# A two-program kernel on eight cores: which program stands on the branch's near side, two loads ahead of the branch, and ten unused products on TensorE

## The chip, the cores and the metric

The kernel runs on the 8 cores of one Trainium2 chip. Each pair of cores works on one sequence of the batch. The metric is device time in microseconds, that of the slowest core.

## What is computed

The reference is a network of two layers on 4 sequences of 512 tokens by 256 features (2048 tokens in all for each weight). Each layer is a mixing block and a feed-forward block, each with a residual and a normalization. The change touches only the start of the first block, the projection to queries, keys, values and gates:

```python
qkvg = x @ Wqkvg.T + bqkvg
q, k, v, gate_raw = jnp.split(qkvg, 4, axis=-1)
q_feat = jax.nn.elu(q) + 1.0
k_feat = jax.nn.elu(k) + 1.0
deposit = k_feat * v
...
gate = jax.nn.sigmoid(gate_raw).reshape(b, n, H, HD).transpose(0, 2, 1, 3)
output = (wave_output * gate).transpose(0, 2, 1, 3).reshape(b, n, d)
return output @ Wout.T + bout
...
x = L0_attn_x
x = _layernorm(x + _L0_attn_ref(x, ...), axis=-1)
x = _layernorm(x + _L0_ffn_ref(x, ...), axis=-1)
x = _layernorm(x + _L1_attn_ref(x, ...), axis=-1)
x = _layernorm(x + _L1_ffn_ref(x, ...), axis=-1)
```

The last two blocks are a convolution with a selective scan, and a mixture of 8 experts of which each token uses two.

## The kernel before, in words

One instruction stream for all cores holds two programs. `FIRST` handles tokens 0 to 1279 and the experts' block; `SECOND` handles all 2048 columns of the first layer and the tokens from 1280 on in the second. In each pair the even core runs `FIRST` and the odd core `SECOND`. No data pass between cores.

`build_program` (before line 187) opens with a small block: SP loads `role`, one word that says which core of the pair this is (L192), and waits for it; GpSimd makes the identity `ident` and some constants (L197 to L202). Then every engine reads `role` (L217) and branches (L220). What `nc.If` holds comes directly behind the branch in each engine's instructions, here `FIRST`; this is the near side. What `nc.Else` holds, `SECOND`, is reached by a jump over it. At the end of the near side each engine has a second branch at L220, over the far side. Inside a program each stage is a block in which every engine has a list of its own, ordered by semaphores.

The first stage of either program is `wave_branch`. SP issues, in this order (L504 to L518): `xT`'s first chunk of 512 columns, the key and value part of the weights `wqkvg`, the bias `bq`, the query part and the gate part, six small tensors (L274 to L277), `xT`'s other three chunks, then `bout`, `wout` and the tokens. The bias is read as 128 partitions of 8 single elements.

The projection is done in eight units, (c, n): half c of the 256 features and chunk n of the columns. TensorE (L571, `products`) makes keys and values of a unit first, then queries and gates. Units 0 and 1 use the fp32 weights and `xT` as they are, each product in two passes. From unit 2 on weights and `xT` are split into a high and a low half in `wmoh_hi` and `wmoh_lo`, and three products of halves stand for one. ScalarE makes the high halves: of all the weights at L662, once both parts of the weights have landed, and of a chunk of `xT` at L679. GpSimd subtracts to get the low halves, L534 and L538. Unit 2 needs the low half of chunk 2.

For each unit ScalarE takes keys from PSUM with the exponential (L674) and the relu (L675), both with a bias from `bq`, then queries and gates (L688 to L690), the last with `bg_half`, half of the gates' bias (L659). VectorE joins them and multiplies (L720, L723), and from unit 2 on also makes the shift kernels. These go to DRAM and come back as `toep`, a load of 4 MB (L288, L290). The matrix products with `toep` (L611), the output projection (L643) and a normalization end the stage. `w_x_in`, a tile of 128 x 2 x 512, waits for the weights of the second layer, which are loaded in the next stage (L1722).

Of the kernel before, what the change touches and what calls it, by code (L numbers as in the profile page):

```python
# [6 lines left out]
F32 = mybir.dt.float32  # L7
# [3 lines left out]
ALU = mybir.AluOpType  # L11
# [3 lines left out]
P = 128  # L15
# [48 lines left out]
def build_program(nc, t, out):  # L64
# [6 lines left out]
    with top:  # L71
# [32 lines left out]
        role = tile(top, "role", [1, 1], I32)  # L104

# [99 lines left out]
        def layers(part):  # L205
            with ExitStack() as A:
                weights = ScanWeights(nc, t, A, tile, sem)
                outside = set(sems)
                xT = tile(A, "xT", [P, KC, SEQ])
# [8 lines left out]
        with nc.If(first_of_pair == 1):  # L218
            layers(FIRST)
        with nc.Else():  # L220
            layers(SECOND)


def layer0(nc, t, part, tile, sem, bank, ident, ones, half_pow, layer_norm, kpad, xT, x2_dram, weights):
    with ExitStack() as L:
# [7 lines left out]
        with ExitStack() as s:  # L233
            wave_branch(nc, t, part, s, tile, sem, bank, ident, ones, tok, xT, wmoh, simn, gate_sig, causal, ident_bf,
                        layer_norm, half_pow, ss, rs, kpad)
# [198 lines left out]
def wave_branch(nc, t, part, s, tile, sem, bank, ident, ones, tok, xT, wmoh, simn, gate_sig, causal, ident_bf, layer_norm,  # L434
                half_pow, ss, rs, kpad):
    wqkvg = tile(s, "wqkvg", [P, KC, 4 * D])
    wout = tile(s, "wout", [P, KC, D])
    bq = tile(s, "bq", [P, 4 * KC])
    bg_half = tile(s, "bg_half", [P, KC])
# [9 lines left out]
                  bq, bg_half, kpad, scratch)  # L449
    bq_in, wkv_in, wqg_in, wout_in, bout_in, bg_ready = (sem(n) for n in (  # L450
# [32 lines left out]

    def chunk_cols(n):
        return slice(n * CHUNK, (n + 1) * CHUNK)
# [8 lines left out]
    with nc.Block() as block:  # L494
        @block.sync
        def _(sp):
            def load_weights(kinds, loaded):
                at = slice(kinds.start * D, kinds.stop * D)
                sp.dma_start(wqkvg[:, :, at], t["WqkvgT"].rearrange("(k p) n -> p k n", p=P)[:, :, at])\
                  .then_inc(loaded, 16)  # L500

# [25 lines left out]
        def _(pool):  # L527
# [6 lines left out]
            pool.tensor_tensor(w_halves[1], wqkvg[:, :, :], w_halves[0].bitcast(F32), ALU.subtract).then_inc(lo_made, 1)  # L534
# [25 lines left out]
        def _(pe):  # L560
            def products(u, kinds, ready):
                c, n = units[u]
                at = slice(n * CHUNK, (n + 1) * CHUNK) if ready is kvp else q_cols(n)
                for kind in kinds:
                    m = kind * KC + c
                    if u < WHOLE:
                        parts = [(wqkvg, xT, k) for k in range(KC)]
                    else:
                        parts = [(w_halves[a], x_halves[b], k) for a, b in ((0, 0), (0, 1), (1, 0)) for k in range(KC)]
# [2965 lines left out]
```

## Time and profile before

| | us |
|---|---|
| median of three runs | 756.84 (755.83 to 794.49) |
| the profiled execution | 756.6 |
| its span, core 3 | 754.8 |
| spans of the odd cores 1, 3, 5, 7 | 754.6, 754.8, 750.3, 753.1 |
| spans of the even cores 0, 2, 4, 6 | 730.5, 727.3, 734.2, 732.5 |
| TensorE busy on core 3 | 646.8 (86%) |
| VectorE busy | 572.1 (76%) |
| ScalarE busy | 426.3 (56%) |
| GpSimd busy | 358.3 (47%) |

A span goes from the first to the last instruction of a core, branches and semaphores included. The busy shares are means over stages with different limits. Branches and semaphores don't count as busy, but the query by line lists them with a q behind the engine's name.

### The profile page before, as it was taken

How to read it: one execution, taken by the hardware profiler on the slowest of the kernel's cores; microseconds unless marked ns; L12 is line 12 of the kernel's file. 1: busy time of each engine (PE TensorE's matmuls, PEld its weight loads, DVE VectorE, ACT ScalarE, POOL GpSimd, SP SyncE). 2: the span in 40 equal slices, each digit the busy share in tenths (PEclk: the TensorE clock that was granted, in tenths of full speed). 3: DMA queues.
4: the chain of work that ended last, by engine and by line, in shares of the span. 5: the costliest groups of instructions: out<-in, count | busy, mean ns of one | idle time of the engine just before them, and what ended most of it. 6: DMA issues, size and time to landing. Idle time of an engine off the chain costs nothing. (4 is left out here: it accounts for less than half of the span.)

```text
span 754.8 us, 10762 instructions; the slowest of 8 cores (727.3 to 754.8 us)
## 1 busy us (share of the span) xinstructions
PE 646.8 (86%) x3768; PEld 467.3 (62%) x3768; DVE 572.1 (76%) x1079; ACT 426.3 (56%) x721; POOL 358.3 (47%) x236
## 2 busy tenths in 40 slices
PE   3969887999999979989998767956977959999986
PEld 1657576888888845658896343322422558887875
DVE  0796677876776757873674985997998669999995
ACT  1764324223322236643332568896988769999970
POOL 2430355203010000016661637775867849999991
PEclk9999997999999979999999876988986979999999
DMA  5515403000000000000001100000000031122121
GB/s 116 182 38 187 168 1 89 1 1 1 1 0 1 0 1 1 1 1 1 1 1 45 54 1 1 1 0 2 0 1 1 3 87 53 56 60 54 54 74 42
DMA packets 20899, 26.14 MB, mean 35 GB/s; under 512 B 5364, under 2 KB 16214, under 8 KB 20582
## 3 DMA queue, kind: packets, MB, share of 16 engines
q1 hardware_dynamic: 20838, 25.38, 11.4%
q8 instruction: 32, 0.52, 0.3%
q14 instruction: 29, 0.24, 0.1%
HBM read 23.71 MB, written 1.66 MB: 34 GB/s over the span
## 5 line engine op out<-in xcount | busy, mean ns | idle before, releaser
L2918 DVE TENSOR_TENSOR_SCAN h<-da,state,PS 128x384 f32<-128x384 f32 x128 | 116.4, 990 | 3.2 <-PE PS L2755 2.3
L1090 DVE SCALAR_TENSOR_TENSOR acc<-PS,rw,acc 128x192 f32<-128x192 f32 x192 | 70.8, 412 | 33.1 <-PE PS L1007 16.0
L912 POOL TENSOR_TENSOR wmoh_lo<-mix,wmoh_hi 128x1024 fp32r<-128x1024 f32 x16 | 38.6, 2416 | 102.9 <-ACT wmoh_hi L907 102.9
L2895 POOL TENSOR_TENSOR hc<-h,c_sb 128x768 f32<-128x768 f32 x43 | 78.3, 1842 | 11.1 <-DVE h L2918 10.5
L2755 PE MATMUL PS<-ident,tok 128*128 128x128 f32 x384 | 61.1, 285 | 9.7 <-DVE h L2918 6.3
L2291 POOL TENSOR_TENSOR dt<-dt,u 128x1024 f32<-128x1024 f32 x22 | 53.6, 2435 | 25.2 <-ACT dt L2507 22.2
L1007 PE MATMUL PS<-wmoh_hi,xhi 128*128 128x512 f32 x192 | 63.1, 410 | 2.7 <-POOL xlo L967 2.7
L2839 ACT ACTIVATE tok<-dtu,b_cols 128x512 f32<-128x512 f32 x96 | 62.0, 715 | 2.0 <-DVE dtu L2903 2.0
L967 POOL TENSOR_TENSOR xlo<-xT,xhi 128x256 fp32r<-128x256 f32 x16 | 11.8, 739 | 107.0 <-ACT xhi L1114 107.0
L1007 PE MATMUL PS<-wmoh_lo,xhi 128*128 128x512 f32 x192 | 61.5, 402 | 0.0
L1007 PE MATMUL PS<-wmoh_hi,xlo 128*128 128x512 f32 x192 | 61.0, 399 | 0.0
L2755 PEld LDWEIGHTS PS<-ident,tok 128*128 128x128 f32 x384 | 44.9, 145 | 21.4 <-DVE h L2918 14.5
L2511 ACT ACTIVATE PS<-dt,a_neg 128x1024 f32<-128x1024 f32 x53 | 57.9, 1107 | 0.1
L2846 ACT ACTIVATE da<-dt,a_neg 128x1536 f32<-128x1536 f32 x32 | 50.4, 1575 | 3.8 <-PEq L2226 3.0
L1114 ACT ACTIVATE xhi<-xT 128x256 fp32r<-128x256 f32 x16 | 6.6, 417 | 65.3 <-PE PS L1007 64.8
L1007 PEld LDWEIGHTS PS<-wmoh_lo,xhi 128*128 128x128 f32 x192 | 37.2, 194 | 8.9
L1007 PEld LDWEIGHTS PS<-wmoh_hi,xlo 128*128 128x128 f32 x192 | 36.8, 192 | 8.7
L1007 PEld LDWEIGHTS PS<-wmoh_hi,xhi 128*128 128x128 f32 x192 | 35.8, 193 | 10.3 <-POOL xlo L967 3.1
L2644 DVE TENSOR_TENSOR h<-PS,u 128x1024 f32<-128x1024 f32 x27 | 32.7, 1217 | 10.3 <-ACT PS L2511 10.1
L2895 POOL TENSOR_TENSOR kept<-h,c_sb 128x768 f32<-128x768 f32 x21 | 38.8, 1848 | 0.4 <-PE PS L2774 0.3
L1434 PE MATMUL PS<-wo_hi,wmoh_hi 128*128 128x256 f32 x128 | 36.2, 283 | 3.0 <-DVE tok L1475 2.2
L1124 ACT ACTIVATE acc<-PS,rw 128x192 f32<-128x192 f32 x64 | 23.2, 419 | 26.3 <-PE PS L1007 19.5
(313 smaller groups left out, 1732.7 us busy)
## 6 DMA issues: line engine op xcount, KB each, us to landing
c_sb<-bc_rows SPq DMA_DIRECT2D x32, 192.0 KB, 3.0
toep<-kernel_rows SPq DMA_DIRECT2D x1, 4096.0 KB, 17.3
scratch<-in_Wmoh SPq DMA_DIRECT2D x2, 1536.0 KB, 7.9
xT<-in_xT SPq DMA_DIRECT2D x4, 512.0 KB, 7.5
tok<-in_x SPq DMA_DIRECT2D x1, 2048.0 KB, 12.8
wo_in<-in_Wo SPq DMA_DIRECT2D x1, 1024.0 KB, 6.0
w_x_in<-in_W_in SPq DMA_DIRECT2D x2, 512.0 KB, 5.4
dt<-in_W_dt SPq DMA_DIRECT2D x1, 1024.0 KB, 5.3
```

The lines of the kernel that those rows point to most:

```text
L912: pool.tensor_tensor(mix_lo[u % 4][:, :, 0:width], mix[:, u % 2, :, 0:width], mix_hi[u % 4][:, :, 0:width].bitcast(F32), ALU.subtract).the ...
L1007: last = pe.matmul(bank(j), x[:, i % 2, k, :], wmoh[part][:, k, j * CHUNK:(j + 1) * CHUNK], start=(q == 0), stop=(q == len(passes) - 1))
L1090: op = dve.scalar_tensor_tensor(acc[:, i % 2, e % 4, :], expert(e), rw[:, i, e:e + 1], acc[:, i % 2, e % 4, :], ALU.mult, ALU.add)
L1434: last = pe.matmul(output_of(pairs[a].start + j), x[u % 4][:, k, j * P:(j + 1) * P], wo[half][:, 4 * h + k, :], start=(h == 0 and alone an ...
L2291: pool.tensor_tensor(product(w, k), product(w, k), u[:, :, cols(w, k)], ALU.mult).then_inc(wr_p, 1)
L2511: act.activation(exp_of(w, k), dt[:, :, cols(w, k)], ACT.Exp, scale=a_neg[:, n:n + 1]).then_inc(ex_d, 1)
L2644: dve.tensor_tensor(product(w, k), exp_of(w, k), u[:, :, cols(w, k)], ALU.mult).then_inc(wr_d, 1)
L2755: op = pe.transpose(fill_bank(x)[:, c * P:(c + 1) * P], bt_at[s_ % 2][:, c, m * P:(m + 1) * P], ident[:, :])
L2839: act.activation(bt_at[s_ % 2][:, c, :], turned(q)[:, c, :], ACT.Copy, scale=b_cols[:, quarters[q][0] // P + c, n:n + 1]).then_inc(pd, 1)
L2846: act.activation(da[:, s_ % 2, :, 0:quarters[q][1]], dt[:, :, span(q)], ACT.Exp, scale=a_neg[:, n:n + 1])\
L2895: pool.tensor_tensor(hc_at[p % 3][:, :, 0:width], h[:, s_ % 2, 2 * j:2 * j + 2, 0:width], c_sb[:, s_ % 3, 0:width].unsqueeze(1).broadcast_ ...
L2918: dve.tensor_tensor_scan(h[:, s_ % 2, m, 0:width], da[:, s_ % 2, m, 0:width], fill_bank(("b", s_, m))[:, 0:width], first, ALU.mult, ALU.ad ...
```

## The change

It swaps the sides: `nc.If` now holds `SECOND`, the odd cores' program, and `nc.Else` holds `FIRST`. `xT` and `w_x_in` become tiles of the whole kernel, and SP issues two loads between that of `role` and the wait for it: `xT`'s first chunk, and the key and value weights into `w_x_in`, which is free until the next stage. The first stage then reads keys and values from `w_x_in` and queries and gates from a tile of their own, `wqg`, so ScalarE's split and GpSimd's subtraction are two instructions each in place of one.

The bias is read as 8 rows of 128 elements. TensorE transposes them into bank 7 behind the first key and value product, and ScalarE copies the result to `bq` and halves the gates' part. Bank 7 is also unit 1's gate bank, so TensorE waits for `bg_ready` at unit 1. Before the wait for the first weights TensorE makes ten products of the identity with itself, into bank 6, which nobody reads.

```diff
@@ build_program, first block
                 sp.dma_start(role[:, :], t["role"]).then_inc(role_in, 16)
+                sp.dma_start(xT[:, :, 0:CHUNK], t["xT"].rearrange("(k p) n -> p k n", p=P)[:, :, 0:CHUNK])\
+                  .then_inc(sem("xT_loaded0"), 16)
+                sp.dma_start(w_x_in[:, :, :], t["WqkvgT"].rearrange("(k p) n -> p k n", p=P)[:, :, D:3 * D])\
+                  .then_inc(sem("wkv_loaded"), 16)
                 sp.wait_ge(role_in, 16)
...
-        with nc.If(first_of_pair == 1):
+        with nc.If(first_of_pair == 0):
+            layers(SECOND)
+        with nc.Else():
             layers(FIRST)
-        with nc.Else():
-            layers(SECOND)
@@ wave_branch
-    wqkvg = tile(s, "wqkvg", [P, KC, 4 * D])
+    wqg = tile(s, "wqg", [P, KC, 2 * D])
...
+    bq_rows = tile(s, "bq_rows", [4 * KC, P])
...
@@ sync
-            load_xT(0)
-            load_weights(range(1, 3), wkv_in)
-            with nc.allow_non_contiguous_dma(reason="a bias, once"):
-                sp.dma_start(bq[:, :], t["bqkvg"].rearrange("(m p) -> p m", p=P)).then_inc(bq_in, 16)
-            load_weights(range(0, 1), wqg_in)
-            load_weights(range(3, 4), wqg_in)
+            for i, kind in enumerate((0, 3)):
+                sp.dma_start(wqg[:, :, i * D:(i + 1) * D],
+                             t["WqkvgT"].rearrange("(k p) n -> p k n", p=P)[:, :, kind * D:(kind + 1) * D]).then_inc(wqg_in, 16)
+                if kind == 0:
+                    sp.dma_start(bq_rows[:, :], t["bqkvg"].rearrange("(m p) -> m p", p=P)).then_inc(bq_in, 16)
@@ gpsimd
-            pool.tensor_tensor(w_halves[1], wqkvg[:, :, :], w_halves[0].bitcast(F32), ALU.subtract).then_inc(lo_made, 1)
+            pool.tensor_tensor(w_halves[1][:, :, D:3 * D], wkv[:, :, :], w_halves[0][:, :, D:3 * D].bitcast(F32), ALU.subtract)
+            pool.tensor_tensor(qg_of(w_halves[1]), wqg_kinds, qg_of(w_halves[0]).bitcast(F32), ALU.subtract).then_inc(lo_made, 1)
@@ tensor
+            for _ in range(10):
+                pe.matmul(bank(6)[:, 0:P], ident[:, :], ident[:, :], start=True, stop=True)
             pe.wait_ge(wkv_in, 16)
...
                 products(u, (1, 2), kvp)
+                if u == 0:
+                    pe.wait_ge(bq_in, 16)
+                    pe.transpose(bank(7)[:, 0:4 * KC], bq_rows[:, :], ident[0:4 * KC, 0:4 * KC]).then_inc(bq_turned, 1)
+                if u == 1:
+                    pe.wait_ge(bg_ready, 1)
@@ scalar
-            act.wait_ge(bq_in, 16)
-            act.mul(bg_half[:, :], bq[:, 3 * KC:4 * KC], 0.5).then_inc(bg_ready, 1)
             act.wait_ge(wkv_in, 16)
+            act.activation(w_halves[0][:, :, D:3 * D], wkv[:, :, :], ACT.Copy)
             act.wait_ge(wqg_in, 2 * 16)
-            act.activation(w_halves[0], wqkvg[:, :, :], ACT.Copy).then_inc(hi_made, 1)
+            act.activation(qg_of(w_halves[0]), wqg_kinds, ACT.Copy).then_inc(hi_made, 1)
+            act.wait_ge(bq_turned, 1)
+            act.activation(bq[:, :], bank(7)[:, 0:4 * KC], ACT.Copy).then_inc(bq_kept, 1)
+            act.mul(bg_half[:, :], bank(7)[:, 3 * KC:4 * KC], 0.5).then_inc(bg_ready, 1)
+            act.wait_ge(bq_kept, 1)
@@ vector
-            dve.wait_ge(bq_in, 16)
+            dve.wait_ge(bq_kept, 1)
```

How this moves the instructions: first TensorE, from the branch that ends the near side to unit 2 of the odd program, before (`wqkvg` are the fp32 weights, `wmoh_hi` and `wmoh_lo` the halves):

```order
L220 UNCONDITIONAL_BRANCH
L559 UNCONDITIONAL_BRANCH
L571 MATMUL PS<-xT,wqkvg 128x512 x16
L571 MATMUL PS<-wmoh_hi 128x512 x2
L571 MATMUL PS<-wmoh_lo,wmoh_hi 128x512 x2
```

and TensorE from the branch on the role to unit 1 of the odd program, now:

```order
L225 COMPARE_AND_BRANCH
L570 UNCONDITIONAL_BRANCH
L588 MATMUL PS<-ident 128x128 x10
L583 MATMUL PS<-xT,w_x_in 128x512 x4
L600 MATMUL PS<-ident,bq_rows 128x8
L583 MATMUL PS<-xT,wqg 128x512 x4
```

The odd program's first rows now stand directly behind the branch on the role; ten products of the identity are ahead of them, and the transpose of the bias is between the key and value products and those of queries and gates of unit 0.

Then SP, from the start of the odd program to `xT`'s other chunks, before:

```order
L495 UNCONDITIONAL_BRANCH
L504 DMA xT<-in_xT 128x2x512
L499 DMA wqkvg<-in_WqkvgT 128x2x512
L510 DMA bq<-in_bqkvg 128x8x1
L499 DMA wqkvg<-in_WqkvgT 128x2x256 x2
L274 DMA freq<-in_wave_frequency 16x1
```

and SP from the load of the role to the same place, now:

```order
L194 DMA role<-in_role 1x1
L195 DMA xT<-in_xT 128x2x512
L197 DMA w_x_in<-in_WqkvgT 128x2x512
L189 UNCONDITIONAL_BRANCH
L222 TENSOR_LOAD role
L222 ISA x2
L225 COMPARE_AND_BRANCH
L511 UNCONDITIONAL_BRANCH
L519 DMA wqg<-in_WqkvgT 128x2x256
L522 DMA bq_rows<-in_bqkvg 8x128
L519 DMA wqg<-in_WqkvgT 128x2x256
L279 DMA freq<-in_wave_frequency 16x1
```

Two transfers have moved ahead of the branch, and the bias, which stood ahead of the query and gate weights, now stands between them. Last, ScalarE at the start of the odd program, before:

```order
L659 ACT_TABLE_LOAD
L659 ACTIVATE bg_half<-bq 128x2
L662 ACTIVATE wmoh_hi<-wqkvg 128x2048
L674 ACTIVATE scratch<-PS,bq 128x512
L675 ACTIVATE scratch<-PS,bq 128x512
```

and now:

```order
L678 ACT_TABLE_LOAD
L678 ACTIVATE wmoh_hi<-w_x_in 128x2x512
L680 ACTIVATE wmoh_hi<-wqg 128x2x2x256
L682 ACTIVATE bq<-PS 128x8
L683 ACTIVATE bg_half<-PS 128x2
L696 ACTIVATE scratch<-PS,bq 128x512
```

The halves of the bias moved behind the split of the weights, and there are four instructions ahead of the first exponential (L696) where there were two.

## Rows read from the trace of the kernel before

**Rows 1.** The page: the first of the lines of the chain that ended last.

```profile
DVE h L2918 5%; PE PS L2755 3%; PE PS L2774 2%; POOL hc L2895 1%; PE PS L3043 1%; PE PS L3008 1%; PE PS L2782 0%; POOL kept L2895 0%; PE PS L3030 0%; PE PS L2746 0%; ACT tok L2839 0%; ACT dtu L2858 0%; DVE tok L160 0%; POOL ln_rstd L154 0%; DVE dtu L2903 0%
```

**Rows 2.** The cores: time from first to last instruction, mean granted clock.

```profile
core 0: 730.5 us, clock 0.927
...
core 3: 754.8 us, clock 0.930
...
core 5: 750.3 us, clock 0.934
```

**Rows 3.** Line L220, the branch, on cores 3, 0 and 2, in this order.

```profile
L220 PEldq COMPARE_BRANCH  x1: 3870/3870/3870, 3.0 to 3.0; - x1
...
L220 PEldq COMPARE_BRANCH  x2: 90/2617/5144, 3.0 to 725.4; - x2
...
L220 PEldq COMPARE_BRANCH  x2: 90/1905/3720, 3.0 to 723.6; - x2
```

**Rows 4.** Timeline, end of core 3: start, us, engine, line, operation.

```profile
747.87 4.27 SPq L3112 DMA_DIRECT2D out<-tok  x3
```

**Rows 5.** Timeline, start of core 3; in brackets the idle time before.

```profile
0.73 0.34 SPq L192 DMA_DIRECT2D role<-in_role  x1
...
3.69 0.43 SPq L504 DMA_DIRECT2D xT<-in_xT  x1
4.16 1.77 SPq L499 DMA_DIRECT2D wqkvg<-in_WqkvgT  x1
5.96 0.54 POOL L295 IOTA ti<- 16x512 int32 x1 [4.25 <-issue]
...
12.95 16.36 PE L571 MATMUL PS<-xT,wqkvg 128*128 128x512 f32 x32 [12.95 <-DMA wqkvg<-in_WqkvgT]
13.35 1.45 SPq L504 DMA_DIRECT2D xT<-in_xT  x3
13.57 0.20 ACT L659 ACTIVATE bg_half<-bq 128x2 f32<-128x2 f32 x1 [6.22 <-DMA bq<-in_bqkvg]
...
15.07 1.91 ACT L662 ACTIVATE wmoh_hi<-wqkvg 128x2048 fp32r<-128x2048 f32 x1 [1.29 <-DMA wqkvg<-in_WqkvgT]
...
19.05 0.69 ACT L674 ACTIVATE scratch<-PS,bq 128x512 f32<-128x512 f32 x1 [2.06 <-PE PS L571]
...
22.73 2.36 POOL L538 TENSOR_TENSOR wmoh_lo<-xT,wmoh_hi 128x1024 fp32r<-128x1024 f32 x1 [1.06 <-ACT wmoh_hi L679]
...
28.75 1.04 PE L571 MATMUL PS<-wmoh_hi 128*128 128x512 f32 x2
```

**Rows 6.** Timeline, start of core 0.

```profile
2.88 1.28 ACT L659 ACT_TABLE_LOAD   x1 [2.88 <-PEq L187]
...
3.21 0.42 SPq L504 DMA_DIRECT2D xT<-in_xT  x1
...
9.94 11.31 PE L571 MATMUL PS<-xT,wqkvg 128*128 128x512 f32 x19 [9.94 <-DMA wqkvg<-in_WqkvgT]
```

**Rows 7.** Timeline of core 3, weight loads of TensorE alone.

```profile
16.52 0.34 PEld L571 LDWEIGHTS PS<-xT,wqkvg 128*128 128x128 f32 x1 [0.52 <-issue]
17.37 0.34 PEld L571 LDWEIGHTS PS<-xT,wqkvg 128*128 128x128 f32 x1 [0.52 <-issue]
...
18.42 0.19 PEld L571 LDWEIGHTS PS<-xT,wqkvg 128*128 128x128 f32 x1 [0.24 <-issue]
18.85 0.19 PEld L571 LDWEIGHTS PS<-xT,wqkvg 128*128 128x128 f32 x1 [0.24 <-issue]
```

**Rows 8.** Core 3, TensorE: windows (granted clock is PEclk), then two restarts.

```profile
13.00:17.90 4.90, 4.90 (x6) 1.00 0.63 108
...
51.90:55.20 3.30, 3.30 (x8) 0.50 0.49 108
...
42.03 0.70 PE L571 MATMUL PS<-wmoh_hi 128*128 128x512 f32 x2 [1.79 <-DVE scratch L723]
...
51.84 1.16 PE L571 MATMUL PS<-wmoh_hi 128*128 128x512 f32 x2 [4.10 <-DVE scratch L723]
```

More of the change, by code:

```diff
@@ L104, in build_program @@
         role = tile(top, "role", [1, 1], I32)
+        xT = tile(top, "xT", [P, KC, SEQ])
+        w_x_in = tile(top, "w_x_in", [P, KC, INNER])
         def layer_norm(name, s, tok, xT=None, groups=None, tr_bank=6, times=1):
@@ L206, in layers @@
             with ExitStack() as A:
-                weights = ScanWeights(nc, t, A, tile, sem)
+                weights = ScanWeights(nc, t, A, tile, sem, w_x_in)
                 outside = set(sems)
-                xT = tile(A, "xT", [P, KC, SEQ])
                 layer0(nc, t, part, tile, sem, bank, ident, ones, half_pow, layer_norm, kpad, xT, x2_dram,
@@ L234, in layer0 @@
             wave_branch(nc, t, part, s, tile, sem, bank, ident, ones, tok, xT, wmoh, simn, gate_sig, causal, ident_bf,
-                        layer_norm, half_pow, ss, rs, kpad)
+                        layer_norm, half_pow, ss, rs, kpad, weights.w_x_in)
         with ExitStack() as s:
@@ L449, in wave_branch @@
                   bq, bg_half, kpad, scratch)
+    bq_turned, bq_kept = sem("bq_turned"), sem("bq_kept")
     bq_in, wkv_in, wqg_in, wout_in, bout_in, bg_ready = (sem(n) for n in (
@@ L482, in wave_branch, with qg_of, of_kind @@
     hi_made, lo_made = sem("wave_hi_ready"), sem("wave_lo_ready")
+    wqg_kinds = wqg[:, :, :].rearrange("p k (i n) -> p k i n", i=2)
+    def qg_of(half):
+        return half.rearrange("p k (i n) -> p k i n", i=4)[:, :, 0:4:3, :]
+    def of_kind(kind, c):
+        side, i = (wkv, kind - 1) if kind in (1, 2) else (wqg, kind // 3)
+        return side[:, :, i * D + c * P:i * D + (c + 1) * P]
     def chunk_cols(n):
@@ L496, in _ @@
         def _(sp):
[L497 to L500, printed above, removed]
             def load_xT(n):
@@ L566, in products @@
                     if u < WHOLE:
-                        parts = [(wqkvg, xT, k) for k in range(KC)]
+                        parts = [(of_kind(kind, c), xT, k) for k in range(KC)]
                     else:
-                        parts = [(w_halves[a], x_halves[b], k) for a, b in ((0, 0), (0, 1), (1, 0)) for k in range(KC)]
+                        parts = [(w_halves[a][:, :, m * P:(m + 1) * P], x_halves[b], k)
+                                 for a, b in ((0, 0), (0, 1), (1, 0)) for k in range(KC)]
                     for j, (w, x, k) in enumerate(parts):
-                        last = pe.matmul(bank(4 * (u % 2) + kind)[:, 0:at.stop - at.start], w[:, k, m * P:(m + 1) * P],
+                        last = pe.matmul(bank(4 * (u % 2) + kind)[:, 0:at.stop - at.start], w[:, k, :],
                                          x[:, k, at], start=(j == 0), stop=(j == len(parts) - 1))
                 last.then_inc(ready, 1)
+            for _ in range(10):
+                pe.matmul(bank(6)[:, 0:P], ident[:, :], ident[:, :], start=True, stop=True)
             pe.wait_ge(wkv_in, 16)
@@ L1686, with __init__ @@
 class ScanWeights:
-    def __init__(self, nc, t, s, tile, sem):
+    def __init__(self, nc, t, s, tile, sem, w_x_in):
         self.nc, self.t = nc, t
-        self.w_x_in = tile(s, "w_x_in", [P, KC, INNER])
+        self.w_x_in = w_x_in
         self.w_x = tile(s, "w_x", [P, KI, 2 * STATE])
```

2 lines of the change are left out of this document (1 added, 1 removed).

## The prediction

> **What bounds the kernel now.** The page comes first. Its chain runs through the scan of the second layer and its products [rows 1], over 600 us behind the lines that are changed. So nothing in the change makes the bound itself faster. All it can do is let the whole program of the slowest core begin earlier or end later. Then the cores: the odd ones are the slow ones, 754.8 us on core 3, and an even one has 24 us less [rows 2]. The time is the slowest core's, so only the odd program counts, and some microseconds more on an even core cost nothing. Cores 3 and 5 run the same program and still differ by 4.5 us. I keep that as the size of what such a program can gain or lose by chance.
>
> The branch itself comes next. On core 3, where the odd program stands on the far side, TensorE's branch lasts 3.870 us, at 3.0 us of the span. On cores 0 and 2, whose program stands on the near side, the first one costs next to nothing, but there is a second one behind the program, over the other side's code: 5.144 us on core 0, from 725.4, and 3.720 us on core 2, from 723.6 [rows 3]. Core 0's 725.4 + 5.1 is 730.5, the end of its span [rows 2, 3]. Core 3 has no such branch: its last stores are issued at 747.87 + 4.27 = 752.1, and the span ends 2.7 us later [rows 2, 4].
>
> Then the first microseconds of core 3 in the timeline [rows 5]. SP issues role at 0.73, xT at 3.69 and the key/value weights at 4.16, an issue that takes 1.77 us. GpSimd begins only at 5.96, after an idle of 4.25. TensorE's first product waits for the weights until 12.95. ScalarE's first exponential (L674), which starts the chain of features on ScalarE and VectorE, waits for TensorE until 19.05. TensorE leaves the first two units at 28.75. Core 0, on the near side, has ScalarE at work at 2.88, issues xT at 3.21 and starts its products at 9.94 [rows 6]. So the far side costs core 3 some 3 us at the start, and the near side costs core 0 four to five at the end.
>
> **The change part by part.** *The branch turned over.* At the start of an odd core this takes away the far jump; at its end it adds one. The price of the new one is that of cores 0 and 2, 3.7 to 5.1 us, and their mean is 4.4 [rows 3]. I take 4.5 (3.7 to 5.4, a few tenths over the longer one, as TensorE has to come to it first). What else ends the program stands in the same order as before. Even cores get the opposite. They have 24 us to spare.
>
> The Trainium skill says of this, on its page Runtime: NRT & Kernel Launch, section Instruction fetch mechanics, that a taken branch whose target isn't in the small window of instructions already fetched stalls until a DMA has brought it. By that rule the near side is not free, it pays at its end instead of its start, which is what the second branch of cores 0 and 2 shows; a reading by which the near side is simply shorter would make the time 4.5 us less than my sum.
>
> *The two loads ahead of the branch.* SP's queue is now role, xT chunk 0, w_x_in, the wait. They are issued right behind role's issue, at 0.73 + 0.34 = 1.07, where core 3 issued the first at 3.69. From that issue to the first product it was 9.94 - 3.21 = 6.7 us on core 0 and 12.95 - 3.69 = 9.3 us on core 3 [rows 5, 6]. The long one belongs to the stalled issue of 1.77 us, beside the far jump, which an odd core no longer has. So I take 6.7: the weights are there at 7.8. The bias used to travel in 1024 pieces of 4 bytes behind these loads; now it comes as 8 rows of 512 bytes after the branch. I take 0.1 for that, so 7.7 (7.1 to 10.4). SP leaves the first block as before, since role landed before 2.9 and the two issues of some 0.45 us end at about 2.0; a few tenths at most.
>
> *Ten products of the identity.* They run on TensorE from its entry at about 3.1. Of two passes each, and with 128 columns where a pass of 512 takes 0.85 us at the slow rate (16.52 to 17.37) and 0.43 at the fast one (18.42 to 18.85) [rows 7], they are 20 x 0.213 = 4.3 us at the slow rate and 2.1 at the fast one. They end at about 7.4, so the weights, at 7.7, are what TensorE waits for. Core 3's first products went at the slow rate for 5 us, from 12.94 to about 18. The view of windows gives a granted clock of 1.00 there, but the spacing is that of 1.2 GHz, as at 51.9 to 55.2, where the granted clock is 0.50 [rows 7, 8]. The eight passes of the first key/value product, which ScalarE waits for, took 19.05 - 12.95 = 6.1 us and at the fast rate would be 8 x 0.43 + 0.1 = 3.5. So the products of the identity buy 2.6 us if the clock is up by 7.7 and stays up. After an idle of 1.79 us at 42.03 TensorE came back at the fast rate, after 4.10 us at 51.84 at the slow one [rows 8]; a gap of 0.3 us is on the safe side. If the clock does not rise, they buy nothing: 0 to 2.6, and I take 2.6.
>
> *The bias turned by TensorE.* Behind the first key/value product stands one small transpose, then two ScalarE operations that read bank 7. Neither is in the trace; the nearest row is the 0.20 us of bg_half [rows 5]. So the transpose is 0.3 on TensorE's path (0 to 0.5), and ScalarE needs two times 0.2 and a wait on itself, 0.6 in all. ScalarE's conversion of the weights, 1.91 us in one, is now two halves of 0.95. The second waits for the query/gate weights, which on core 3 came 15.07 - 12.95 = 2.1 us behind the first product [rows 5]: 9.8, done at 10.8. That stands beside TensorE's 7.7 + 3.5 = 11.2 and costs nothing; without that cover each microsecond costs one. First exponential: 11.2 + 0.3 + 0.6 = 12.1, against 19.05: 7.0 us earlier. TensorE reaches unit 2 after 32 x 0.43 = 13.7 us and the transpose: 7.7 + 13.7 + 0.3 = 21.7 against 28.75: 7.0 us earlier also.
>
> *What is late next.* SP issues nine transfers behind the branch before the next xT chunk. At 0.47 us each that is 3.2 + 4.2 = 7.4; at core 3's pace (3.69 to 13.35 for eleven) it is 11.1. With 6.7 to land, chunk 1 is there between 14.1 and 17.8, and TensorE wants it at 14.9. So 0 to 2.9 is given back; I take 0, because the pace of core 3 was that of the far jump. GpSimd's low half of chunk 2 starts at 22.73 and takes 2.36, so it is ready at 25.1, 3.6 us before TensorE reads it [rows 5]. This chain hangs on loads and on ScalarE, and moves by about 6: the slack shrinks to some 2.5. The two halves of GpSimd's subtraction add up to the one of before. The Toeplitz load and all that follows depends on VectorE's chain, which moves with the first exponential.
>
> *Sum*, against the profiled execution's own time of 756.6 (span 754.8 and 1.8 around it): 4.4 for the earlier and quicker loads beyond the clock's 2.6, together 7.0, off; 4.5 for the jump on. 756.6 - 7.0 + 4.5 = 754.1. The median of the three runs, 756.84, is 0.2 above that execution, so the forecast is 754.3, a span of 752.3.
>
> **The rivals.** *The start is not as early as it looks (slower).* A megabyte of loads is now in flight while every engine crosses the branch, and whatever instructions it fetches there come by the same DMA engines. On core 3 the issue of the weights took 1.77 us and the loads 9.3 instead of 6.7. If this happens to the loads issued at 1.07, the weights are there at 10.4, after a gap of 3.0 us in which the clock may or may not fall: the start is 4.4 us earlier, or 1.8. With a jump of 5.4 the time is 756.6 - 4.4 + 5.4 = 757.6, or 760.2; it decides from a head start below 4.5. For it: rows 5. Against it: those rows are of a far jump, and core 0 shows neither.
>
> *The last jump costs nothing that is timed.* TensorE has finished its work long before, and if the time ends with the stores, the gain stays whole: 754.3 - 4.5 = 749.8. Against it: on core 0 the span ends with this branch [rows 2, 3]. For it: the 1.8 us around the span may cover part.
>
> *The clock stays down.* Ten short products may not bring it up by 7.7: 754.3 + 2.6 = 756.9. Against it, core 3's five slow microseconds are about as long as the stretch from 3.1 to 7.7.
>
> *The head start is given back or doubled later.* The spread of 4.5 us between cores 3 and 5 shows that the same program loses or gains that much by how GpSimd, VectorE and TensorE's clock happen to fall. The worst of four cores is what is timed; with half of it either way, 752 to 756.5. That the odd program is not the one moved is excluded: the first rows of TensorE's new order are its.
>
> **How the numbers follow.** The forecast has 0.50; late loads 0.15; no price for the last jump 0.13; clock down 0.10; shifts later on 0.12, half to each side. The range of 750.0 to 758.5 leaves out the worst of the late loads and the best of the free jump, under 2 in 10 together. What a measurement of this kernel can tell from no change is about 2%, 15 us. No case here comes near that. So within 2% has 0.95; faster 0.03, should the worst of four cores fall well in the scan; slower 0.02.
>
> **What would show it right or wrong.** In the profile after, on core 3: the first product with w_x_in at 7.7 and passes 0.43 apart from the start; the first exponential at about 12; unit 2 at about 22; no wait of TensorE for xT chunk 1; a branch of 3.7 to 5.4 us on TensorE behind the last barrier, and even cores whose span ends about 3 us behind their stores. A first product at 10 or later, or passes of 0.85, would make the step of loads or of clock wrong. An odd core without the last branch, or an end of the work (the last store's issue, now 752.1) that is not 7 us earlier though unit 2 was, would make the sum wrong.

## The result and the profile after

The changed kernel takes 759.46 us in the median of 19 runs (756.48 to 772.66), the kernel before 756.53 on the same chips (19 runs, 754.78 to 794.49). The ratio is 1.0035 [1.0024, 1.0046]: within 2%, and some 2.7 us slower. Forecast were 754.3 us and a range of 750.0 to 758.5, so the prediction is wrong, in its sign too. In some executions of most kernels here, and in all of e1_swap_only and e13 to e15, one die or both had a granted clock of 0.90 or less and the time was some 8 to 50 us longer; executions and cores without this are called undisturbed below, and of those four kernels only undisturbed cores and differences within one execution are used.

The profiled execution took 759.63 us. The view of cores, to be read beside [rows 2]:

```profile
core 0: 731.6 us, clock 0.924
core 1: 752.3 us, clock 0.930
...
core 3: 752.3 us, clock 0.930
...
core 5: 755.7 us, clock 0.925
...
core 7: 750.7 us, clock 0.931
```

The longest span is 0.9 us longer than before (754.8), the time 3.0 us. So two microseconds of the loss lie outside the spans: 759.6 - 755.7 = 3.9 where it was 1.8. All undisturbed executions say the same as this one: the mean of the longest span went from 754.4 to 755.1, and what is outside from 1.8 to 3.7. Next the branch, now line L225, on cores 0, 3 and 5 (ns min/median/max, then first and last start), which answers to [rows 3]:

```profile
L225 PEldq COMPARE_BRANCH  x1: 7130/7130/7130, 3.1 to 3.1; - x1
...
L225 PEldq COMPARE_BRANCH  x2: 90/1788/3487, 3.2 to 748.8; - x2
...
L225 PEldq COMPARE_BRANCH  x2: 90/1918/3747, 3.2 to 752.0; - x2
```

The odd cores pay 0.09 us at the start and 3.5 to 4.2 at the end. The even core 0 pays 7.1 at the start, where the odd ones paid 3.9 to 4.3 before; a megabyte of loads is in flight now. Now the start of core 3 in the timeline, for [rows 5]:

```profile
1.15 0.42 SPq L195 DMA_DIRECT2D xT<-in_xT  x1
1.62 0.45 SPq L197 DMA_DIRECT2D w_x_in<-in_WqkvgT  x1
...
3.30 4.63 PE L588 MATMUL PS<-ident 128*128 128x128 f32 x20 [3.30 <-PEq L189]
...
9.48 5.12 PE L583 MATMUL PS<-xT,w_x_in 128*128 128x512 f32 x8 [1.55 <-DMA w_x_in<-in_WqkvgT]
...
11.35 0.34 PEld L583 LDWEIGHTS PS<-xT,w_x_in 128*128 128x128 f32 x1 [0.52 <-issue]
12.20 0.28 PEld L583 LDWEIGHTS PS<-xT,w_x_in 128*128 128x128 f32 x1 [0.52 <-issue]
...
12.73 0.19 PEld L583 LDWEIGHTS PS<-xT,w_x_in 128*128 128x128 f32 x1 [0.24 <-issue]
13.16 0.19 PEld L583 LDWEIGHTS PS<-xT,w_x_in 128*128 128x128 f32 x1 [0.24 <-issue]
...
15.01 0.69 ACT L696 ACTIVATE scratch<-PS,bq 128x512 f32<-128x512 f32 x1
```

and of core 5, TensorE and ScalarE:

```profile
3.30 4.32 PE L588 MATMUL PS<-ident 128*128 128x128 f32 x20 [3.30 <-PEq L189]
7.46 3.60 PE L583 MATMUL PS<-xT,w_x_in 128*128 128x512 f32 x8
...
12.02 0.69 ACT L696 ACTIVATE scratch<-PS,bq 128x512 f32<-128x512 f32 x1
```

On core 5 the weights are there as the ten products end, the eight passes take 3.6 us, and the first exponential stands at 12.02: the forecast (7.7, 3.5, 12.1) almost to the row. On core 3 the same loads come two microseconds later. There is a gap of 1.55 us, the passes come 0.85 apart again (11.35 to 12.20) until about 12.7 and 0.43 after it (12.73 to 13.16), and the eight take 5.1. TensorE waits for xT's chunk 1 on no odd core, and reaches unit 2 at 21.1 to 24.7.

What comes behind the start is best read in one table. Each entry is the mean of the odd cores in its kernel's profiled execution; "outside" is the time less the longest span, a mean over all executions.

| kernel | first product | first exponential | Toeplitz load | last store | last branch | span | outside |
|---|---|---|---|---|---|---|---|
| before | 12.6 | 18.5 | 50.9 | 750.2 | none | 753.2 | 1.8 |
| after | 8.5 | 13.2 | 47.5 | 745.3 | 3.8 | 752.7 | 3.7 |
| e1 swap only | 10.4 | 16.7 | 50.7 | 750.3 | 3.7 | 757.6 | 1.9 |
| e2 no swap | 13.5 | 17.8 | 50.1 | 748.4 | none | 751.4 | 2.1 |
| e3 no products | 9.3 | 15.8 | 49.8 | 748.5 | 3.5 | 755.7 | 2.1 |
| e4 near, clearing early | 9.2 | 14.6 | 46.9 | 744.3 | 4.0 | 752.0 | 3.8 |
| e5 nothing on the far side | 8.3 | 13.5 | 47.5 | 745.3 | 0.3 | 749.2 | 1.7 |
| e6 six products | 8.2 | 13.2 | 47.1 | 746.2 | 4.0 | 753.8 | 2.2 |
| e7 sixteen products | 9.4 | 13.4 | 47.4 | 746.5 | 4.1 | 754.2 | 2.1 |
| e8 far, clearing early, ten | 13.0 | 18.7 | 49.2 | 747.3 | none | 750.3 | 2.0 |
| e9 before, clearing early | 12.1 | 18.1 | 49.4 | 746.8 | none | 749.8 | 1.8 |
| e10 as e8, sixteen | 12.7 | 16.8 | 47.3 | 743.2 | none | 746.2 | 2.3 |
| e11 far, loads ahead, none | 9.6 | 15.9 | 46.7 | 745.1 | none | 748.1 | 2.0 |
| e12 as e8, none | 12.2 | 18.7 | 49.3 | 744.0 | none | 747.0 | 2.0 |

(The last stores and spans of e1, e4 and e11 are those of cores 1, 3, 7, of 1, 5, 7 and of 3, 5, 7.) In the changed kernel the head start is 5.3 us at the first exponential, 3.4 when the Toeplitz load is issued and 4.9 at the last store. On the slowest core it is less: before, the last of the four stores was issued at 751.8 (core 3), now at 748.3 (core 5), 3.5 us earlier. From there to the end of the span it was 3.0 us and is 7.4. So the two profiled executions differ by -3.5 + 4.4 + 2.1 = +3.0 us. The end of core 5, and below it what moved in its last 10.7 us by queue (packets, MB, share of 16 engines):

```profile
744.19 4.60 SPq L3134 DMA_DIRECT2D out<-tok  x3
...
q14 instruction: 5, 0.04, 1.2%
q8 instruction: 1, 0.02, 0.8%
```

Core 3 of the kernel before moves no instructions from 747 on; there the only queue is that of the stores. Now two bursts of instruction packets, five and four of them, follow the branch: on core 3 they start 0.9 to 1.4 us and 4.3 to 4.6 us behind the branch's start, the second burst 0.8 to 1.1 us behind the end of the span.

Of the 1.9 us that are lost by the Toeplitz load, the larger part stands on VectorE and GpSimd. Core 3, VectorE, then GpSimd, then TensorE:

```profile
39.70 0.69 DVE L766 SCALAR_TENSOR_TENSOR qg<-scratch,qf 128x512 f32<-128x512 f32 x1 [0.50 <-issue]
...
40.83 4.10 DVE L385 COPY fcx<-fc 16x256 f32<-16x256 f32 x1
...
46.80 0.48 DVE L396 TENSOR_SCALAR toep<-toep,sm 16x512 f32<-16x512 f32 x1
...
40.64 2.40 POOL L549 TENSOR_TENSOR wmoh_lo<-xT,wmoh_hi 128x1024 fp32r<-128x1024 f32 x1 [5.21 <-ACT wmoh_hi L701]
42.98 1.81 POOL L551 MEMSET dpad<- 128x2048 f32 x1
...
49.49 1.19 PE L583 MATMUL PS<-wmoh_hi 128*128 128x512 f32 x2 [5.83 <-DVE scratch L745]
```

and the same in the kernel before:

```profile
44.47 0.28 DVE L380 COPY fcx<-fc 16x256 f32<-16x256 f32 x1
...
46.62 3.01 DVE L391 TENSOR_SCALAR toep<-toep,sm 16x512 f32<-16x512 f32 x1
...
44.69 2.92 POOL L538 TENSOR_TENSOR wmoh_lo<-xT,wmoh_hi 128x1024 fp32r<-128x1024 f32 x1 [5.20 <-ACT wmoh_hi L679]
47.55 1.80 POOL L540 MEMSET dpad<- 128x2048 f32 x1
```

Before, the copy of `fcx` began 0.22 us ahead of GpSimd's subtraction and took 0.28; what was held was the later step on `toep`, 3.01 us, until the clearing of `dpad` ended. Now the copy begins 0.19 us behind the subtraction and is held through subtraction and clearing, 4.10; the later step takes 0.48. That is 3.8 lost and 2.5 won, 1.3 net, beside an idle of 0.50 us ahead of L766 that the kernel before doesn't have there. TensorE waits 5.83 us for this chain where it waited 4.10 [rows 8], and comes back with passes of the slow rate, as before.

On the other odd cores it is the same (4.1 us), but for core 5, where the small step just ahead of the copy is held for 4.11 instead. Core 5 loses more on the way: 35.4 us from first exponential to Toeplitz load, where cores 1, 3 and 7 need 34.0 and the kernel before 32.3 to 32.7. On core 5 ScalarE waits 2.14 us for a chunk of xT ahead of 15.43, and two steps of VectorE, L733 at 15.91 and L742 at 21.15, take 3.78 and 2.72 us where on core 1 they take 1.56 and 0.69.

### The profile page after: what moved, and what is told of

Same layout as the page of the kernel before. It is cut to its first block and busy times, and to the rows that moved or that the text cites. A ratio compares the mean times of both kernels' runs of the same rounds, so it can differ in the third digit from the quotient of the medians.

```text
span 755.7 us, 10812 instructions; the slowest of 8 cores (729.4 to 755.7 us)
## 1 busy us (share of the span) xinstructions
PE 648.8 (86%) x3789; PEld 470.4 (62%) x3789; DVE 577.1 (76%) x1079; ACT 426.5 (56%) x723; POOL 357.6 (47%) x237
## 5 line engine op out<-in xcount | busy, mean ns | idle before, releaser
L2666 DVE TENSOR_TENSOR h<-PS,u 128x1024 f32<-128x1024 f32 x27 | 32.7, 1218 | 10.2 <-ACT PS L2533 10.0
```

The costliest lines, as they stand in the source:

```text
L2666: dve.tensor_tensor(product(w, k), exp_of(w, k), u[:, :, cols(w, k)], ALU.mult).then_inc(wr_d, 1)
```

## The experiments

**Which part costs, and which pays.** First the branch alone, and everything but the branch.

```diff
@@ e1_swap_only, from the kernel before
-        with nc.If(first_of_pair == 1):
-            layers(FIRST)
+        with nc.If(first_of_pair == 0):
+            layers(SECOND)
         with nc.Else():
-            layers(SECOND)
+            layers(FIRST)
@@ e2_no_swap, from the kernel after: the same the other way round
```

> The kernel before with nothing but the two sides of the branch turned over. Theory A (the near side pays at its end): the odd cores' first product comes at about 9.5 us instead of 12.6, their last store is issued about 3 us earlier (mean of before 750.2, so 747), and behind it comes a branch of 3.5 to 4.2 us on TensorE; the time lies 3.5 to 4.5 us above the longest span, where before it was 1.8. Time 2 to 3 us longer than before, ratio 1.003 to 1.004. Rival B (only what stands in the span counts, the 2 us outside are something else of the change): time 0.5 to 1 us longer, ratio about 1.001, 1.8 us above the span. Rival C (the last branch costs nothing): 3 us shorter, 0.996.

> The changed kernel with the odd program back on the far side. Theory (the far jump is slowed by the loads in flight, as on the even cores of the changed kernel): TensorE's first branch on odd cores lasts 5.7 to 7.1 us, the ten products of the identity stand behind it and end at 13 to 14.7, the first exponential comes at 17.5 to 19.5, no earlier than the 18.5 of before; no branch at the end, time 1.8 us above the span. Time like before, within 1.5 us, ratio 0.998 to 1.002, and some 2.5 us less than the changed kernel. Rival (the loads ahead pay by themselves on either side): first exponential at 13 to 14 and a time of 751, ratio 0.994.

e1: 771.48 us, with no undisturbed execution, so the ratio of 1.0212 tells nothing. In the profiled one cores 1, 3 and 7 were undisturbed and had spans of 757.2, 758.0 and 757.7, 3.5 us over their mean of before (754.6, 754.8, 753.1). Over all executions the undisturbed odd cores have a mean span of 756.0, before 752.3. Core 3, the branch, then VectorE:

```profile
L220 PEldq COMPARE_BRANCH  x2: 90/1928/3767, 3.0 to 754.2; - x2
...
41.51 0.69 DVE L744 SCALAR_TENSOR_TENSOR qg<-scratch,qf 128x512 f32<-128x512 f32 x1 [0.51 <-issue]
...
42.64 4.08 DVE L380 COPY fcx<-fc 16x256 f32<-16x256 f32 x1
```

The swap alone starts the products 2.2 us earlier, and by the Toeplitz load nothing of it is left (50.7 against 50.9). The idle of half a microsecond and the copy of 4.1 us come with the swap, without any other part of the change. At the end it adds its branch of 3.7. The last stores of these three cores are 0.9 us earlier than before (750.3 against 751.2), so the swap alone loses nearly the whole of its last jump. The time outside is 1.9 us, so theory A was wrong there: the near side alone doesn't bring the 3.7.

e2: 756.71 us, 0.9997 [0.9981, 1.0012]. Without the swap the rest wins nothing in time. Core 3, branch, then TensorE:

```profile
L225 PEldq COMPARE_BRANCH  x1: 5930/5930/5930, 3.1 to 3.1; - x1
...
9.12 4.21 PE L588 MATMUL PS<-ident 128*128 128x128 f32 x20 [9.12 <-issue]
13.16 3.60 PE L583 MATMUL PS<-xT,w_x_in 128*128 128x512 f32 x8
```

The far jump takes 5.4 to 6.7 us with the loads in flight, the products of the identity start at 9.1 only, and they now stand on the path: there is no wait for the weights when they end, and in e11, with the same loads and without the products, the first product starts at 9.6 already.

**How many products.** The count is 10 in the kernel after.

```diff
@@ e3_no_ident: no loop; e6_ident_6, e7_ident_16, e13_ident_9, e14_ident_11, e15_ident_13: that number
-            for _ in range(10):
+            for _ in range(16):
                 pe.matmul(bank(6)[:, 0:P], ident[:, :], ident[:, :], start=True, stop=True)
```

> The changed kernel without the ten products of the identity. Theory: the first product on odd cores comes as now (7.5 to 9.5), five to eight of the first passes take 0.85 us instead of 0.43, and from first product to first exponential it is 5.9 us (mean of before) instead of 4.7 (mean of the changed kernel): time 1.2 us longer than the changed kernel, ratio to before about 1.005. Rival (they buy the 2.6 of the prediction): 2.6 us longer, 1.007. Rival (what they buy is lost again at VectorE's wait for GpSimd): as the changed kernel, 1.0035.

> The changed kernel with 6 products of the identity in place of 10. What is asked: why the time lies 3.7 us above the longest span with the ten, but only 1.9 to 2.1 above it with none or with the branch alone turned over. Theory (where the code behind TensorE's last branch falls in what is fetched at once decides, and TensorE's code is shorter here by four products): 2.0 us above the span. Rival (a product ahead of the weights costs something at the end): 3 us or more. The clock: six slow products last 2.6 us and end at 5.9, so the slow passes are between none and all; first exponential between 13.2 (ten) and 15.8 (none).

> The changed kernel with 16 products of the identity. They end at about 3.3 + 16 x 0.43 = 10.1 us at the slow rate, or at 9.3 if the clock rises on the way; the first product of weights starts then (9.3 to 10.2 on all odd cores) and is fast from the first pass: first exponential at 14, 0.8 later than with ten, and none as late as 15. Above the span: 2.0 or 3.7 us, by where the code falls; if with 6, 10 and 16 it does not grow in order, it is a matter of position, not of the number of products.

e3: 761.71 us, 1.0066 [1.0040, 1.0092]. Core 3, TensorE, then ScalarE:

```profile
9.35 6.69 PE L583 MATMUL PS<-xT,w_x_in 128*128 128x512 f32 x8 [9.35 <-DMA w_x_in<-in_WqkvgT]
...
16.44 0.69 ACT L694 ACTIVATE scratch<-PS,bq 128x512 f32<-128x512 f32 x1
```

Without them the first eight passes take 6.7 us on core 3, and the mean first exponential is 15.8 against 13.2. Not all of these 2.6 us are the products': the weights came 0.9 us later in this execution (first product at 9.3 against 8.5). From first product to first exponential it is 6.5 us with none, 4.7 with ten and 4.0 with sixteen, so ten buy 1.8 us and sixteen 2.4, where the forecast gave ten 2.6. Six have the same mean exponential (13.2) and the time is 758.88, 1.0031 [1.0011, 1.0050]. Sixteen give 758.29, 1.0028 [1.0016, 1.0040]; their end at 9.6 leaves core 3 no gap, and its first eight passes are fast:

```profile
3.30 6.42 PE L588 MATMUL PS<-ident 128*128 128x128 f32 x32 [3.30 <-PEq L189]
9.55 3.60 PE L583 MATMUL PS<-xT,w_x_in 128*128 128x512 f32 x8
...
13.56 0.69 ACT L696 ACTIVATE scratch<-PS,bq 128x512 f32<-128x512 f32 x1
```

All four odd cores then have the exponential between 13.2 and 13.6 (after: 12.02 to 15.01). The length of the gap alone doesn't decide, though. Core 5 of e6 idles for 1.23 us between its six products and the weights, and its eight passes are fast all the same:

```profile
7.45 3.70 PE L583 MATMUL PS<-xT,w_x_in 128*128 128x512 f32 x8 [1.23 <-DMA w_x_in<-in_WqkvgT]
```

And something that nobody had in mind shows in the last column of the table: with 0, 6 or 16 products the time outside the spans is 2.1 to 2.2 us, with 10 it is 3.7. Three more counts went for this:

> The changed kernel with 9 products of the identity, one less. Theory (position of the code): the time above the longest span is a step function of the number of instructions, so it is 3.7 us here too if the step lies further off, or 2.1 if it lies between 9 and 10; what it can't be is something between. Rival (the number of products itself costs it): 3.3 to 3.5 us, and more with 11 and 13.

> The same with 11. Theory: 3.7 or 2.1 us above the longest span, nothing between. Rival: 4.0 us.

> The same with 13. Theory: 2.1 us above the longest span, as with 16. Rival: 4.7 us.

None of the three has an undisturbed execution (769.14, 770.53 and 768.42 us), but time less longest span is a difference within one execution: 2.3 to 2.5, 2.0 to 2.5 and 1.9 to 2.7. With ten it is 3.4 to 4.4. So it grows neither with the number nor in a step at it; of seven counts ten alone has it. It is there in e4 also (3.8), which keeps the ten on the near side, and not in e2 and e8 (2.1 and 2.0), where the ten stand on the far side. What it is worth in time is less clear: with six and sixteen it is 1.5 to 1.6 us smaller, but their longest spans are 1.4 and 1.1 us longer (756.5 and 756.1 against 755.1), and the times of undisturbed executions are 758.7 and 758.2 against 758.8.

**What stands behind the last branch.**

```diff
@@ e5_no_far, from the kernel after
         with nc.Else():
-            layers(FIRST)
+            with nc.Block() as block:
+                @block.sync
+                def _(sp):
+                    sp.wait_ge(sem("xT_loaded0"), 16)
+                    sp.wait_ge(sem("wkv_loaded"), 16)
```

It leaves out the whole program of the even cores, and with it half of the outputs.

> The changed kernel with nothing on the far side: the even cores leave their whole program out and only wait for the two loads, so half of the outputs is missing. The odd program is the same. Theory (the near side pays at the end for the jump over the far program's code): TensorE's last branch on odd cores falls from 3.5 to 4.2 us to some tenths, and from the issue of the last store to the end of the timed execution it takes 5 to 6 us, where the changed kernel took 11.3 and the kernel before 4.9. Time 6 us below the changed kernel by this alone, 751 to 754 with whatever the missing traffic of the even cores gives. Rival (the end is long for some other reason, semaphores or stores): still 9 us or more from the last store on.

754.75 us, 0.9973 [0.9957, 0.9989], 4.4 us under the kernel after (means of undisturbed executions 754.3 and 758.8). Core 3, its span, then its branch:

```profile
core 3: 749.3 us, clock 0.932
...
L225 PEldq COMPARE_BRANCH  x2: 90/204/319, 3.2 to 748.9; - x2
```

First exponential, Toeplitz load and last store are those of the kernel after. The branch falls from 3.8 to 0.3, and the time outside from 3.7 to 1.7, though the gain of 4.4 is less than the 6 that were expected. So the cost of the last branch hangs on the code that lies between near side and end, not on the branch as an instruction. For the time outside this is weaker, as e5 also leaves the even cores without work from 12 us on.

**The held copy.** The clearing of `dpad` needs nothing and can stand at GpSimd's start.

```diff
@@ e4_memset_early from the kernel after, e9_before_memset from the kernel before
+            pool.memset(dpad[:, :, :, :], 0.0).then_inc(dz, 1)
             pool.wait_ge(hi_made, 1)
...
-            pool.memset(dpad[:, :, :, :], 0.0).then_inc(dz, 1)
```

> The changed kernel with GpSimd's clearing of dpad (1.8 us) moved ahead of its first wait, where GpSimd is idle. Theory (VectorE's copy of fcx was held for 4.1 us by GpSimd's subtraction and this clearing, one behind the other): the copy ends 1.8 us earlier, TensorE's idle before unit 6 goes from 5.8 to about 4 us on core 3, the Toeplitz store is issued 1.8 us earlier: time 1.8 to 3.5 us shorter than the changed kernel, ratio to before 0.999 to 1.001. Rival (VectorE is held by the subtraction anyway, or a later wait takes the gain): no difference, 1.0035.

> The kernel before with nothing but the clearing of dpad moved into GpSimd's idle time. Theory (VectorE's last step of the shift kernels waits for GpSimd's subtraction and for this clearing: 3.0 us on core 3 for an operation of 0.4): from first exponential to the Toeplitz store 30.5 us instead of 32.5, and 2 us less in the end, 754.3, ratio 0.9973. Rival (a later wait takes it back): 1.000. Rival (VectorE's wait is for the subtraction alone, in this kernel it falls otherwise): 1 us, 0.9987.

e4: 758.35 us, 1.0014 [0.9993, 1.0035]. Core 1, VectorE, then GpSimd:

```profile
41.80 2.37 DVE L385 COPY fcx<-fc 16x256 f32<-16x256 f32 x1
...
5.89 1.79 POOL L543 MEMSET dpad<- 128x2048 f32 x1
...
41.62 2.41 POOL L550 TENSOR_TENSOR wmoh_lo<-xT,wmoh_hi 128x1024 fp32r<-128x1024 f32 x1 [5.22 <-ACT wmoh_hi L701]
```

The copy lasts as long as the one GpSimd instruction that is left: 2.4 instead of 4.1. From first exponential to Toeplitz load it is now 32.2 us, where cores 1, 3 and 7 of the kernel after took 34.0, so the clearing's part of the hold is worth about 1.8 us there. In the time of undisturbed executions 1.6 are left (757.2 against 758.8), a little less than the 1.8 to 3.5 expected. From the kernel before the same edit gives 753.86 us, 0.9965 [0.9945, 0.9985], close to the 754.3 expected: the one version with all outputs whose interval lies below 1. Its core 3, VectorE:

```profile
44.76 0.28 DVE L380 COPY fcx<-fc 16x256 f32<-16x256 f32 x1
44.97 2.85 DVE L382 TENSOR_TENSOR toep<-toep 16x512 f32<-16x512 f32 x1
...
49.11 0.47 DVE L391 TENSOR_SCALAR toep<-toep,sm 16x512 f32<-16x512 f32 x1
```

The last step takes 0.47 us where it took 3.01. On this core GpSimd's subtraction starts 0.07 us behind the copy and the step after the copy is held for 2.85; on the other three odd cores nothing is held, and they need 30.6 us from first exponential to Toeplitz load, two less than before.

**The far side with the rest of the change.**

```diff
@@ e8_far_memset, from the kernel after
-        with nc.If(first_of_pair == 0):
-            layers(SECOND)
+        with nc.If(first_of_pair == 1):
+            layers(FIRST)
...
-                sp.dma_start(xT[:, :, 0:CHUNK], t["xT"].rearrange("(k p) n -> p k n", p=P)[:, :, 0:CHUNK])\
-                  .then_inc(sem("xT_loaded0"), 16)
...
+            load_xT(0)
+            sp.dma_start(wkv[:, :, :], t["WqkvgT"].rearrange("(k p) n -> p k n", p=P)[:, :, D:3 * D]).then_inc(wkv_in, 16)
             for i, kind in enumerate((0, 3)):
...
+            pool.memset(dpad[:, :, :, :], 0.0).then_inc(dz, 1)
             pool.wait_ge(hi_made, 1)
@@ e10_far16_memset: e8 with 16 products; e12_far_noident_memset: e8 with none
@@ e11_far_ahead_noident: e8 with the loads left ahead of the branch, and no products
```

> The branch as before (odd program on the far side), all loads behind it as before, but the bias as 8 rows turned by TensorE, ten products of the identity in the wait for the weights, and the clearing of dpad moved into GpSimd's idle time. Theory: first product at 12.5 as before, fast from the first pass, first exponential at 17.0 instead of 18.5, the Toeplitz store 2 us earlier relative to it, no branch at the end and 1.8 us above the span: 3 us less than before, 753, ratio 0.996. Rival (bias and clock give nothing, only the clearing does): 2 us less, 0.9975. Rival (both are lost later): 1.000.

> As e8 (odd program far, loads behind the branch, bias turned, dpad cleared early), with 16 products of the identity. With ten, three of four odd cores were still slow when the weights came. Theory: 16 run from 7.1 to about 13, no gap is left ahead of the weights, all passes are fast: from first product to first exponential 4.1 to 4.4 us on all odd cores, first exponential 17.2 (e8: 18.7), time 752, 1.3 less than e8's undisturbed 753.3, ratio 0.9945. Rival (they end later than the weights and take back what the clock gives): as e8.

> Odd program far, the two loads ahead of the branch, bias turned, no products of the identity, dpad cleared early. Theory: TensorE's far jump lasts 5.4 to 6.7 us with the loads in flight and ends at 9 to 10; the first product comes there, not at 13.5, but with slow passes: first exponential at 15.8 to 16.5, 2.2 earlier than before; with the clearing 4 us less in all: 752.2, ratio 0.9947. Rival (ScalarE, VectorE and GpSimd reach their code so late that the query and gate weights, issued behind the branch, are what is late): first exponential at 17.5 or later, 753.5.

> As e8 without the products of the identity: the bias turned by TensorE and dpad cleared early alone, on the kernel before. Theory (the bias in 1024 single elements takes room among the loads; turned, it gives little): first product at 12.3, first exponential at 18.2 to 18.7, time 754 to 754.5, as e9; then the bias gives under 0.5 us. Rival: e8's 753.3, then the ten products gave nothing there.

e8: 754.17 us, 0.9991 [0.9937, 1.0045]. Behind the far jump the ten products on core 3 end 2.0 us before the weights come, and the mean exponential is no earlier than with none (18.7 both, e12), where 17.0 was expected. Here too the weights came later in the one trace than in the other: behind the first product it is 5.7 us with ten and 6.5 with none. With sixteen the gap is closed: on core 3 they run from 6.70 to 12.5, the product starts at 12.68 and needs 3.7 us, and the mean exponential is 16.8. e10 measured 758.51 us in the median of 14 runs (750.59 to 780.52), 0.9985 [0.9947, 1.0023]; e11 761.66, 0.9972 [0.9930, 1.0013]; e12 758.65 in 4 runs, no ratio. Their undisturbed executions have means of 752.2, 751.5 and 753.0 against 756.1 before, the lowest here, but these are only 7 of 14, 4 of 11 and 2 of 4. That any of them is the better kernel in the median is not shown. The undisturbed odd cores of all executions do say that the work itself got shorter: their mean span is 746.5 us in e10 and 746.9 in e11, against 752.3 before, 748.6 in e9 and 752.7 in the kernel after.

## Why the prediction was wrong

**What bounds the kernel, and who counts: right.** The odd cores set the time, and the even ones took 7.1 us of jump without being seen.

**Head start of 7.0 us: 5.3, and 3.5 where it counts.** The mechanism was right, core 5 followed it to 0.3 us. Three sizes were off. The weights came at 7.5 to 9.5, 8.5 in the mean, and not at 7.7: 6.7 us from issue to product was one core's number, used for all. The rival of the late loads had 10.4, so the truth lay between. Where the weights came late, as on core 3, the "gap of 0.3 us on the safe side" was one of 1.55, and part of the clock's gain was missing; e7 gets it on all four cores by closing the gap. In the mean the ten bought 1.8 and not 2.6, against e3, and e6 shows that a gap of 1.23 need not cost anything, so the gap as the cause is argued and not shown. And the 7.0 was reckoned from core 3's 19.05, while the mean of the four before was 18.5.

**"VectorE's chain moves with the first exponential": the failed step of the middle.** Of 5.3 us, 1.9 were gone by the Toeplitz load. GpSimd's subtraction and VectorE's copy begin about 0.2 us apart, and which comes first decides between 0.28 and 4.10 us. The prediction had read the wait of 3.01 us for neither engine in the trace of before. e1 shows that the swap alone brings it about, e4 and e9 that the length of the hold is that of GpSimd's work. What turns the order is 0.41 us between the two engines, and VectorE's new idle of 0.5 ahead of L766 is about that long; that it is the cause is argued, not shown. Why VectorE idles 0.5 us ahead of L766 in every kernel with the odd program on the near side, and in neither the kernel before nor e2 at that place, no run settles; that this idle is a wait for instructions is only a guess. Later gains and losses of about a microsecond (745.3 is 4.9 earlier again) weren't traced.

**The last jump, +4.5: right.** 3.8 on the branch and 0.6 more between the last store and the branch made 4.4.

**The time outside the span, "1.8 around it" as before: the second failed step.** It became 3.7 to 3.9. It was taken for a constant, for which there was no reason but the one kernel. e5 shows that it comes back down with the far side gone, the six other counts that it does so with the far side there. A guess was that some engine's code ends in a piece that is fetched by itself. The traces don't bear it out: about the last branch the odd cores fetch the same five and four instruction packets with no product or nine (e3, e13) as with ten. The cause stays open.

**The slowest of four.** The forecast subtracted mean gains from the slowest core. The slowest moved by 3.5 where the mean moved by 4.9: core 5, the fastest to start, was the slowest at the end. The rival of gains "given back or doubled later" named this with 0.12.

In sum: -7.0 became -3.5, +4.5 was 4.4, 0 was 2.1. The rival on the slower side asked for a head start below 4.5 with a jump of 5.4. Head start on the slowest core was below 4.5, but not by late loads in the main, and the step outside the span stood in no case. That its 757.6 to 760.2 us hold the measured time is luck.

## What to carry to other kernels

A program put on a branch's near side still pays for the code that it jumps over, at its end, so such a swap is worth only what the earlier start keeps until the last store, on the slowest core. Before counting on a head start, look in the rows for pairs of instructions on GpSimd and VectorE that begin within tenths of a microsecond: in e1 one such pair and an idle of 0.5 us took nearly all that the earlier start had won, and taking GpSimd's second instruction out of the way (here one line, 0.35% of the time) was worth more than the whole change. Busy work for TensorE's clock paid most where it ended as the real work began (e7, e10), and took back most of what the loads ahead had won where a late start put it on the path (e2).

## What the runs showed of the hardware

**A held VectorE.** The Trainium skill (SBUF — State Buffer, section Who interferes with whom) says that VectorE and GpSimd share a pair of ports, and that where instructions of both need it, it goes for a whole instruction to whoever issues first, while the other is fully blocked. The trace agrees: the copy that began 0.22 us ahead took 0.28 us and GpSimd's subtraction 2.92 instead of 2.4; the one 0.19 us behind took 4.10. VectorE isn't let in between two GpSimd instructions back to back either: 4.10 us is 2.40 and 1.81 together, and it was 2.37 with one (e4).

**A jump over code, at the end.** TensorE's last branch took 3.5 to 4.2 us over the even program and 0.2 to 0.3 over almost nothing (e5). On core 5 four packets of the instruction queue q14 and one of q8 start while the branch lasts, in e5 none. By the Trainium skill (Runtime: NRT & Kernel Launch, section Instruction fetch mechanics) a taken branch out of what is already fetched stalls until a DMA has brought the target; the trace agrees. With a megabyte of loads in flight a far jump at the start took TensorE 5.4 to 8.1 us over all kernels and cores here, and 3.2 to 4.3 without.

**TensorE's clock at the start.** From 9.5 to 14.6 on core 3 the granted clock reads 1.00 while the first four passes are 0.85 us apart, the rate of 1.2 GHz, which at 49.5 to 53.0 has a granted clock of 0.50 (TensorE's windows: length, busy, clock, DMA share, GB/s):

```profile
9.50:14.60 5.10, 5.10 (x9) 1.00 0.94 278
...
49.50:53.00 3.50, 3.50 (x8) 0.50 0.89 273
```

TensorE had worked for 4.6 us before that first stretch and then idled for 1.55; on core 5, with no idle between, the passes were fast, and on core 5 of e6 they were so after 2.9 us of work and an idle of 1.23.

**Time after the span.** The kernel before took 1.8 us more than its longest core and the one after 3.7; with nine or eleven products instead of ten it was 2.0 to 2.5. A term of that size belongs in the range of any forecast of a few microseconds.
